# Building the low-bit one-hots of a graph layer's dense units with four VectorE instructions in place of one

## The edit

`lhot` of a unit is made of four instructions, one for each subgroup. Each compares the 128 numbers of `iota_l` with one scalar per partition. Before, one instruction compared two tensors, both broadcast to 4 by 128 columns. The values are the same, and the last of the four tells TensorE.

```diff
                 for u in range(TPG):
                     w = WID[u]
                     dve.tensor_scalar(jhot[:, i % HOTS, JAT[u]:JAT[u] + HB * w], iota_j[w][:, :],
                                       float(t * HB * w), jkey[:, g, u:u + 1], ALU.add, ALU.is_equal)
-                dve.tensor_tensor(lhot[:, i % HOTS, :, :], iota_l[:, :].unsqueeze(1).to_broadcast([P, TPG, P]),
-                                  lkey[:, g, :].unsqueeze(2).to_broadcast([P, TPG, P]), ALU.is_equal).then_inc(dhot_ok, 1)
+                for u in range(TPG):
+                    m = dve.tensor_scalar(lhot[:, i % HOTS, u, :], iota_l[:, :], lkey[:, g, u:u + 1], None, ALU.is_equal)
+                m.then_inc(dhot_ok, 1)
```

## The computation

```python
h = jnp.maximum(_layernorm(x, axis=-1), 0.0)
# _L0_gnn_ref(h, W_e, b_e, W_n, b_n, src, dst, edge_type, node_type):
src = node_feature[edge_src]
parts = [jax.nn.relu(node_feature)]
for t in range(n_types):
    msg = jax.nn.relu(src @ W_e[t].T + b_e[t])
    msg = jnp.where((edge_type == t)[:, None], msg, jnp.zeros((), msg.dtype))
    parts.append(jax.ops.segment_sum(msg, edge_dst, num_segments=N))
agg = jnp.concatenate(parts, axis=1)
for t in range(n_types):
    o = agg @ W_n[t].T + b_n[t]
    updated = jnp.where((node_type == t)[:, None], o, updated)
return updated + node_feature
# x = x + that
```

## Where the time went without the edit

| | |
|---|---|
| median of 3 runs | 1800.71 us (1793.74 to 1808.26) |
| profiled execution, its own time | 1806.93 us |
| span of its profile | 1804.8 us |
| mean granted TensorE clock | 0.89 of full speed |
| busy: PE, DVE, ACT, POOL | 84%, 56%, 31%, 63% |
| chain that ended last, by engine | PE 56%, DVE 16%, unnamed releaser 14%, issue 8%, ACT 4% |
| L1004, `lhot`, 128x512, 396 instructions | 268.8 us busy, mean 679 ns |
| L1002, `jhot`, 1584 instructions | 439.6 us busy, mean 338 ns |

### One profiled run, no edit

One profiled execution on the slowest core, in us unless ns is written; L12 is line 12 of the kernel. 1 busy time (PEld: TensorE's weight loads), 2 busy tenths in 40 slices (PEclk: granted clock), 3 DMA queues, 4 the chain that ended last, 5 costly groups with the idle time before them and its releaser, 6 DMA issues.

```text
span 1804.8 us, 27316 instructions
## 1 busy us (share of the span) xinstructions
PE 1511.5 (84%) x9388; PEld 1187.3 (66%) x9388; DVE 1018.6 (56%) x3411; ACT 561.0 (31%) x1093; POOL 1134.4 (63%) x1100
## 2 busy tenths in 40 slices
PE   6957898888888877979888899868888888899887
PEld 2445677776776655767766677656676676677774
DVE  7565555565655556555555555556555565556632
ACT  5652222232222243323222222243222222223310
POOL 0067676666666665767777677665676665667660
PEclk9976988989899887989988888988898898899997
DMA  5442111111111222111111111222121221111210
GB/s 201 152 112 54 48 46 49 48 47 48 48 49 48 68 62 66 49 49 46 47 48 47 48 47 49 61 79 57 47 52 45 52 50 45 47 48 50 55 50 15
DMA packets 79701, 105.18 MB, mean 58 GB/s; under 512 B 20278, under 2 KB 59349, under 8 KB 79563
## 3 DMA queue, kind: packets, MB, share of 16 engines
q0 software_dynamic: 34688, 71.11, 15.6%
q1 hardware_dynamic: 43997, 31.29, 5.5%
q10 hardware_dynamic: 878, 1.02, 0.2%
HBM read 90.53 MB, written 12.80 MB: 57 GB/s over the span
## 4 chain that ended last, share of the span: by engine, by line
PE 56%; DVE 16%; another core or an unknown queue 14%; issue 8%; ACT 4%; DVEq 1%; ACTq 0%
PE ps L569 21%; PE ps L555 14%; PE ps L541 9%; DVE arena L1002 6%; PE ps L592 4%; DVE lhot L1004 4%; PE ps L488 3%; DVE acc L986 2%; PE ps L590 2%; ACT arena L726 2%; DVE work L1026 1%; ACT mem L737 1%; PE ps L486 1%; DVE xr L1041 1%
## 5 line engine op out<-in xcount | busy, mean ns | idle before, releaser
L437 POOL DMA_INDIRECT rows<-message_table,idx x1084 | 1130.7, 1043 | 623.9 <-issue 293.5
L726 ACT CAST arena<-ps 128x500 f16<-128x500 f32 x792 | 426.1, 580 | 1019.6 <-PE ps L555 485.8
L569 PE MATMUL ps<-mem,arena 128*120 128x384 bf16 x3234 | 682.5, 355 | 42.1 <-issue 38.0
L569 PEld LDWEIGHTS ps<-mem,arena 128*120 128x120 f16 x3234 | 457.3, 147 | 167.7 <-issue 72.0
L555 PE MATMUL ps<-arena,lhot 128*128 128x200 bf16 (+1 forms) x3168 | 442.7, 291 | 62.9 <-issue 49.3
L986 DVE TENSOR_TENSOR acc<-ps,acc 128x20 f32 (+1 forms) x667 | 129.5, 194 | 586.0 <-remote 391.4
L1002 DVE TENSOR_SCALAR arena<-iota_j,jkey 128x400 bf16<-128x400 f16 (+2 forms) x1584 | 439.6, 338 | 11.5 <-remote 8.8
L555 PEld LDWEIGHTS ps<-arena,lhot 128*128 128x128 bf16 x3168 | 335.5, 112 | 134.5 <-issue 88.8
L541 PEld LDWEIGHTS ps<-onehot,rows 128*128 128x128 f32 x2168 | 292.5, 204 | 78.4 <-issue 71.8
L541 PE MATMUL ps<-onehot,rows 128*128 128x27 f32 x2168 | 286.4, 273 | 65.1 <-DVE acc L986 39.5
L1004 DVE TENSOR_TENSOR lhot<-iota_l,lkey 128x512 bf16<-128x512 f16 x396 | 268.8, 679 | 0.0
(11 more groups left out here) (109 smaller groups left out, 413.0 us busy)
## 6 DMA issues: line engine op xcount, KB each, us to landing
rows<-message_table,idx POOLq DMA_INDIRECT x1084
message_table<-work SPq DMA_DIRECT2D x48, 192.0 KB, 1.8
work<-message_table SPq DMA_DIRECT2D x18, 448.0 KB
xr<-in_x_dram SPq DMA_DIRECT2D x48, 64.0 KB
out_dram<-xr SPq DMA_DIRECT2D x48, 64.0 KB
work<-message_table SPq DMA_DIRECT2D x3, 384.0 KB
arena<-in_L_gnn_W_n_dram ACTq DMA_DIRECT2D x1, 768.0 KB, 10.0
acc<-in_src_dram SPq DMA_DIRECT2D x3, 256.0 KB
```

The lines of the kernel that those rows point to most:

```text
L437: pool.indirect_dma_start(out=rows[:, g % SLOTS, u, :], out_offset=None, in_=table_rows, in_offset=bass.IndirectOffsetOnAxis(ap=idx[:, g, ...
L569: m = pe.matmul(psQ[q % 2][0:BG * WG, 0:3 * D], counts[q % 2][:, c * MC + e, :], planes[:, c * MC + e, :, :].rearrange("p v d -> p (v d)") ...
L726: act.copy(counts[q % 2][:, half * HH:(half + 1) * HH, k * WG:(k + 1) * WG], psB[m % 4][:, 0:HH * WG].rearrange("p (h w) -> p h w", w=WG)) ...
```

## Timing with the edit

Change in run time: +2.4%.

The changed kernel takes 1844.71 us (median, 1828.93 to 1849.78), the kernel before 1800.83 us beside it: ratio 1.0239, 95% interval 1.0200 to 1.0279. That is 2.4% slower, above the predicted range of 1785 to 1829 us. The ratios leave out the few slow executions, those over 1.5% above the fastest of the same kernel, while the medians hold all of them. The profiled execution took 1830.68 us with a span of 1828.6 us, one of the quicker ones, so between the two profiles the span grows by 24 us and not by the 44 us of the medians. The granted TensorE clock is the same, 0.89.

What follows compares the result with a forecast made beforehand. TensorE was taken to set most of the pace in the long dense stage. From a span of 1804.8 us, 0.05 us more per unit made 20 us of VectorE time, 30% of it paid, 6 us: 1807 us, 8 in 10 between 1785 and 1829.

Steps and rivals of the forecast that it cites:

- the length of the four instructions: VectorE, line 1004: four 128-column instructions take 0.65 us per unit in place of 0.60 us, 0.05 us more.
- four calm instructions: VectorE's low one-hots: four 128-column instructions without unsteadiness take about 0.57 us, near the old one.
- unsteadiness: Line 1002 varies, 0.93 against 1.13 us; four more instructions of its kind should lose about 0.08 us per unit.
- the upper bound of 0.93 us: Four line 1002 instructions, 1600 columns, took 0.93 us; the four new ones cost this if only the instruction costs.
- the share of the length that is paid: Line 1004: about 30% of its 238 us lies on the path, charged for any change of its length.
- 4% of the chain of waits: Line 1004's share of the waits that set the span: about 72 us of 1804.8 us.
- nothing else moves: Outside VectorE's low one-hots no cost: TensorE's matmuls read the same tile and wait for the last of the four.
- The term for the length: VectorE, line 1004: 0.05 us more per unit, 20 us in all, of which 30% is 6 us.
- slow case: Each 128-column instruction costs as much as line 1002's: 39 us more, 1840 us; slower by over 1% had chance 0.26.

## Afterwards

### Why the prediction was wrong

**The main cause.** The prediction was 1807 us, 8 times in 10 between 1785 and 1829; the kernel took 1844.71 us. It became slower because the low one-hots (line 1004) of each of the 396 dense units are now four instructions that read and write columns, by their number, and not because VectorE takes longer over them. Four two-tensor instructions of 64 columns made a unit shorter, 542 ns in place of 601 ns, and the kernel still took 1859.18 us beside 1822.18 us, 2.0% more. Four instructions cost 2.0 to 2.4% in every shape that was run, and the 95% intervals of these four ratios overlap. Length is from the first start to the start of the next operation; a two-tensor instruction compares two broadcast tensors, a scalar one compares columns with a number per partition:

| low one-hots of a unit | length on VectorE | ratio to before | 95% interval |
|---|---|---|---|
| one two-tensor, 384 columns (fourth subgroup left out) | 468 ns | 0.9949 | 0.9908 to 0.9990 |
| one two-tensor, 512 columns (before) | 601 ns | 1 | |
| two two-tensor, 256 columns each | 669 ns | 1.0042 | 0.9999 to 1.0085 |
| four two-tensor, 64 columns each (half left out) | 542 ns | 1.0196 | 1.0149 to 1.0244 |
| four scalar, 64 columns each (half left out) | 603 ns | 1.0213 | 1.0137 to 1.0290 |
| four scalar, 128 columns each (the change) | 668 ns | 1.0239 | 1.0200 to 1.0279 |
| four two-tensor, 128 columns each | 807 ns | 1.0227 | 1.0134 to 1.0320 |

Among the four-instruction kernels the length differs by up to 265 ns a unit, 105 us over 396 units, and the ratios by 0.4% at most (about 8 us). At nearly one length, 601 and 603 ns, one instruction and four differ by 2.1%. Two instructions cost 0.4%, at most 0.9%; an equal price for each further instruction, about 0.7%, would fit, but how the price grows from one to four was not shown.

**Right by luck: the length of the four instructions.** The prediction put them at 0.65 us in place of 0.60 us, as 0.57 us for four calm instructions and 0.08 us for unsteadiness. The trace has 668 and 601 ns, but not by this sum: the shortest four took 641 ns and the median is 650 ns, so the calm price was some 0.07 us too low and the unsteadiness, about 0.02 us, some 0.06 us too high. Nor do the rows give 0.57 us: that 400 and 450 columns cost the same speaks for a price near the upper bound of 0.93 us. What was right is that each instruction has a fixed part. The Trainium skill, page "VectorE: DVE Perf Modes", section "The TRN2 errata — SBUF-src ops pay a fixed extra latency per instruction", says that every instruction pays such a part anew, so that small tiles pay it often. The runs agree: four two-tensor instructions of 128 columns took 807 ns, one of 512 took 601 ns, so each further one adds 69 ns.

**Right in kind, probably too high: the share of the length that is paid.** The prediction charged 30% of any change of length, by the instruction's 4% of the chain of waits. With 133 ns taken from each unit (53 us) the kernel gained 0.5%, 9 us, about a sixth; the interval is 3 to 31%, so 30% is not excluded by this run alone. Among the kernels with four instructions, whose lengths differ by up to 105 us over the 396 units, 30% would be 1.7%, and the ratios of the shortest and the longest differ by 0.3%.

**Wrong: that length is the only price.** This is the step that failed. The prediction said that nothing else moves, because TensorE's matmuls read the same tile and wait for the last of the four, and so it put the number of instructions at nothing. The term for the length, 6 us, was of the right size: two instructions of the same length as the four cost 0.4%, some 8 us. The loss was 44 us, so the missing term, for four instructions in place of one, is about 36 us. The prediction's slow case did name 1840 us, but by a length of 0.93 us for the four instructions, and they took 0.668 us; that it came near is chance.

**Where the time is.** In the two profiled executions the stage from the first to the last dense unit took 1620.4 us before and 1664.6 us after. TensorE idles 38 us more over the run, at the same granted clock of 0.89. Its matmuls hardly wait for the low one-hots themselves (2.6 us before, 4.7 us after; their weight loads 3.5 and 12.3 us); its wait before the node blocks' transposes, for ScalarE's norm, grew from 47.5 to 103.7 us. In the profiles of the other four-instruction kernels that wait is 80.2 to 96.3 us, in those of the other edits, with one or two, 61.4 to 78.7 us. One profile of each is a hint, and this wait is where the delay comes out, not shown to be where it starts.

**What is excluded, and what stays open.**
- Instructions as such: 1188 more in VectorE's program, three per unit as the change adds, gave a ratio of 1.0009 as increments of a semaphore that nobody reads, and 1.0001 as fills of one column outside the units.
- Their place alone: the same fills inside each unit, between the high one-hots and the low ones, gave 1.0035, with an upper bound of 1.0084.
- The scalar form: two-tensor instructions lose as much. The Trainium skill, page "SBUF — State Buffer", section "SBUF: two separate sides", has a rule that would blame it, that a scalar instruction in a fast mode can keep GpSimd from writing descriptors. This case does not bear that out: the gathers' mean fell, from 1043 to 972 ns, as the profiles of both kernels show. Nor does the gathers' time go with the loss: it is 1013 ns with two instructions of 256 columns (1.0042) and 1011 ns with four two-tensor ones of 128 (1.0227).
- Open: by which path three more column instructions per unit delay the others. Three two-tensor instructions of 64 columns put outside the unit, into a scratch tile that nobody reads, gave 1.0114 with an interval of 1.0012 to 1.0216, which leaves open whether it matters where they stand and that they write the one-hot. Three such instructions into a scratch tile inside the unit were not run.

### What to carry to other kernels

In this kernel an engine that is busy for 56% was relieved of 53 us of work for a gain of 0.5%, and yet splitting one of its instructions in four cost 2%: the length of an instruction and the number of them are two prices. When a change splits an instruction, test the number by itself, by one run with as many instructions and less work in each; here that run, with four instructions of 64 columns, told number from length and form. A share of the chain of waits prices a change of length at most, and here the price came out lower, about a sixth of the work taken away (interval 3 to 31%) where the share said 30%.

### What the runs showed of the hardware that was not expected

TensorE's signals can come out microseconds after the profile has its matmuls done. The timeline of all engines in the changed kernel, start and us until the last end, in brackets the idle time before and what ended it:

```profile
1077.54 0.97 PE L555 MATMUL ps<-arena,lhot 128*128 128x200 bf16 x8
...
1080.61 0.18 PE L541 MATMUL ps<-onehot,rows 128*128 128x27 f32 x1 [0.27 <-issue]
...
1082.06 0.57 ACT L726 CAST arena<-ps 128x500 f16<-128x500 f32 x1 [3.70 <-remote]
...
1085.05 1.05 ACT L726 CAST arena<-ps 128x500 f16<-128x500 f32 x2 [2.41 <-remote]
1085.47 0.22 DVE L986 TENSOR_TENSOR acc<-ps,acc 128x60 f32 x1 [4.33 <-remote]
1085.52 0.94 POOL L437 DMA_INDIRECT rows<-message_table,idx  x1 [2.28 <-remote]
```

The counts of line 555 are over at 1078.51 and the sparse matmuls at 1080.80, by records whose ends are modelled, so the work itself may have ended later than they say. ScalarE, idle, takes the last two counts only at 1085.05, and VectorE and GpSimd, idle too, get the sparse sum's signal at 1085.47 and 1085.52. The kernel before has such stretches as well: VectorE's wait at this sum for a releaser that the profile can't name is 391.4 us in 103 waits there, and in the changed kernel it is less, 322.3 us in 106. What holds the signals was not found, and that the added instructions lengthen these stretches was not shown.

A fill of one column per partition is nearly free on VectorE: 1188 of them outside the units cover 23.3 us by their records, VectorE's whole busy time rose by 9.2 us (1018.6 to 1027.8), and three together span 0.08 us.

GpSimd's gathers last longer the wider VectorE's two-tensor instructions are. Their mean is 972 ns with the low one-hots in scalar instructions; in two-tensor ones it is 978 ns at 64 columns each, 1011 at 128, 1013 at 256, 1020 at 384 and 1043 at 512, and with three more of 64 columns into a scratch tile it is 1084 ns. Each figure is from one profile; why it is so was not tested.
